# Short alternatives in the expert blocks, and a new order in the attention, of a fused attention and expert kernel

## What was changed

- The four whole forms go. A routed block's hidden part is always two splits: 256 columns, and then a second one of 256, 304 or 384 columns. Only TensorE's 16 matmuls of the second split are in alternatives; TensorE alone branches, and ScalarE and VectorE process the full second width of 384. The fifth tile of the down products stands in a short alternative of its own.
- In the attention the squares' sums of the first quarter come a head later, ahead of the scores; from g = 31 on the scores stand behind the first half of the next query product, VectorE masks them behind the next gates, and what is left over of a quarter's last tiles (gate, rank, place) is spread in another order. Three output products of the last quarter are computed for 15 of 16 heads ahead of the last head's outputs.
- At the start, the transfer of the own rows goes ahead of the first key weights, their transposes go behind the prefix's first value product, and the gates of g = 0 behind them. VectorE's clearing of buffers goes first, but for `x2T`, which goes last.

```diff
-BLOCKS += [(e, CAP // 128, [(0, CAP // 2), (CAP // 2, CAP // 2)]) for e in range(NX)]
+BLOCKS += [(e, CAP // 128, [(0, 256), (256, CAP - 256)]) for e in range(NX)]
-FORMS = [((0, 480),), ((0, 512),), ((0, 272), (272, 272)), ((0, 320), (320, 320))]
-FTILES = (4, 4, 5, 5)
+WIDTHS = (256, 304, CAP - 256)
...
     def pe_program(self, t):
...
         self.pe_v(t, 0, 0)
-        self.pe_k(t, 0)
         for i in range(4):
             self.pe_ln(t, 1, i, self.xp[3 + i])
+        self.pe_k(t, 0)
         self.pe_v(t, 1, 0)
...
                 self.pe_kt(t, g)
+                if g > 1:
+                    self.pe_ss(t, g - 2)
                 self.pe_sc(t, g)
...
                 self.pe_u(t, g)
-                if g:
-                    self.pe_ss(t, g - 1)
...
+            if g == NG - 1:
+
+                self.pe_wo(t, 4, 0, 0, 0, 15)
             self.pe_kt(t, g)
-            self.pe_sc(t, g)
+            if g == 31:
+                self.pe_ss(t, 29)
+            if q >= 2 and 1 <= h <= 3:
+                self.pe_left(t, q - 1, h, self.take)
             if h in (2, 5, 8, 11) and q < 4:
                 self.pe_ln(t, q + 1, h // 3, self.xb)
-            if q >= 2 and 1 <= h <= 3:
-                self.pe_left(t, q - 1, h, self.take)
             if g + 1 < NG:
                 self.pe_q(t, g + 1, 0)
+            self.pe_sc(t, g)
+            if g == NG - 1:
+                self.pe_wo(t, 4, 0, 1, 0, 15)
             self.pe_u(t, g)
...
+        self.pe_wo(t, 4, 0, 2, 0, 15)
         self.pe_o(t, NG - 1)
...
     def pe_hidden(self, t, b, splits):
...
+                    if s and 0 < b < NB - 1:
+
+                        with t.If(self.count > 256 + WIDTHS[0]):
+                            with t.If(self.count > 256 + WIDTHS[1]):
+                                self.pe_tail(t, b, c, wh, bk, WIDTHS[2])
+                            with t.Else():
+                                self.pe_tail(t, b, c, wh, bk, WIDTHS[1])
+                        with t.Else():
+                            self.pe_tail(t, b, c, wh, bk, WIDTHS[0])
+                        continue
...
+    def pe_tail(self, t, b, c, wh, bk, w):
+
+        for k in range(16):
+            ins = t.matmul(self.ps[:, bk, 0:w], self.wr[c % NRING][:, k * 128:(k + 1) * 128],
+                           self.xg[(b - 1) % 2][:, k, 256:256 + w], start=(k == 0), stop=(k == 15))
+        ins.then_inc(self.t_u3 if wh else self.t_h, 1)
...
+                with t.If(count[b - 1] > 512):
+                    self.pe_fifth(t, b, True)
+                last = self.free8[mark:]
+                del self.free8[mark:]
                 with t.Else():
-                    with t.If(count[b - 1] > 480):
-                        self.pe_block(t, b, 1)
-                    with t.Else():
-                        self.pe_block(t, b, 0)
...
+                    self.pe_fifth(t, b, False)
+                self.free8[mark:] = last
...
     def dve_program(self, v):
...
-            self.dve_mask(v, g)
+            if q >= 2 and 2 <= h <= 3:
+                self.dve_rank(v, 4 * (q - 2) + h)
+            if q >= 2 and 1 <= h <= 2:
+                self.dve_lg(v, 4 * (q - 2) + 1 + h)
             if g + 1 < NG:
                 self.dve_gates(v, g + 1)
-            if q >= 2 and 1 <= h <= 3:
-                self.dve_left(v, q - 1, h)
+            self.dve_mask(v, g)
             self.dve_state(v, g)
...
         self.pool_wv(p, 0, 0)
-        self.pool_wk(p, 0)
         for i in range(4):
             p.dma_start(self.xp[3 + i][:, :], self.x_own[i * 128:(i + 1) * 128, :]).then_inc(self.d_xp[3 + i], 16)
+        self.pool_wk(p, 0)
```

More of the change, by code:

```diff
@@ L449, in pe_v, with pe_wo @@
             ins.then_inc(self.t_v, 1)
-    def pe_wo(self, t, q, tt, dg):
-        b = self.take(t, ("wo", q, tt, dg), (self.v_y1, wo_count(q, tt, dg)))
-        for f in range(16):
+    def pe_wo(self, t, q, tt, dg, f0=0, f1=16):
+        if f0 == 0:
+            t.wait_ge(self.d_wo, 256)
+            t.wait_ge(self.a_sq, 16 * (q - 1) + f1)
+            self.take(t, ("wo", q, tt, dg), (self.v_y1, wo_count(q, tt, dg)))
+        b = self.bank["wo", q, tt, dg]
+        for f in range(f0, f1):
             ins = t.matmul(self.ps[:, b, :], self.ob[:, f, tt * 128:(tt + 1) * 128],
                            self.wo[:, f, dg * 512:(dg + 1) * 512], start=(f == 0), stop=(f == 15))
-        ins.then_inc(self.t_wo, 1)
+        if f1 == 16:
+            ins.then_inc(self.t_wo, 1)
     def pe_x2(self, t, n, take):
@@ L489, in pe_wo_block @@
             for dg in range(4):
-                self.pe_wo(t, q, tt, dg)
+                self.pe_wo(t, q, tt, dg, 15 if (q, tt) == (4, 0) and dg < 3 else 0)
                 if dg == 0 and tt >= 2:
@@ L656, in pe_ffn, with pe_hidden @@
         for b in range(NB):
+            if 0 < b < NB - 1:
+                self.count = count[b - 1]
+            self.pe_hidden(t, b, BLOCKS[b][2])
             if b == 0:
[L658 to L662, removed]
+                t.wait_ge(self.v_flag, 1)
+                count = [t.value_load(self.rows[0:1, e:e + 1]) for e in range(NX)]
+            if b < NX:
+                self.pe_xg(t, b)
+            self.pe_down(t, b)
+            if 0 < b < NB - 1:
+                mark = len(self.free8)
                 with t.If(count[b - 1] > 512):
-                    with t.If(count[b - 1] > 544):
-                        self.pe_block(t, b, 3)
-                    with t.Else():
-                        self.pe_block(t, b, 2)
+                    self.pe_fifth(t, b, True)
+                last = self.free8[mark:]
+                del self.free8[mark:]
                 with t.Else():
-                    with t.If(count[b - 1] > 480):
-                        self.pe_block(t, b, 1)
-                    with t.Else():
-                        self.pe_block(t, b, 0)
[L673 to L693, removed]
+                    self.pe_fifth(t, b, False)
+                self.free8[mark:] = last
+    def pe_hidden(self, t, b, splits):
         if 0 < b < NB - 1:
@@ L716, in pe_hidden @@
                             rhs = self.s3x[s][:, :, k * 128:(k + 1) * 128]
-                        ins = t.matmul(self.ps[:, bk, 0:w], self.wr[c % NRING][:, k * 128:(k + 1) * 128],
-                                       rhs, start=(k == 0), stop=(k == 15))
-                    ins.then_inc(self.t_u3 if wh else self.t_h, step)
+                        ins = t.matmul(self.ps[:, bk, 0:w], self.wr[c % NRING][:, k * 128:(k + 1) * 128], rhs,
+                                       start=(k == 0), stop=(k == 15))
@@ L720, in pe_hidden @@
+                    ins.then_inc(self.t_u3 if wh else self.t_h, 1)
             if b == 0 and ic < 3:
                 self.pe_left(t, 4, ic + 1, self.take8)
-    def pe_down(self, t, b, rows, cols=1024):
+    def pe_tail(self, t, b, c, wh, bk, w):
+        for k in range(16):
+            ins = t.matmul(self.ps[:, bk, 0:w], self.wr[c % NRING][:, k * 128:(k + 1) * 128],
+                           self.xg[(b - 1) % 2][:, k, 256:256 + w], start=(k == 0), stop=(k == 15))
+        ins.then_inc(self.t_u3 if wh else self.t_h, 1)
@@ L725, in pe_down @@
+    def pe_down(self, t, b):
         nt, splits = BLOCKS[b][1], BLOCKS[b][2]
         t.wait_ge(self.v_g, HN[b, 7, len(splits) - 1])
-        for tt in range(nt):
+        for ic in range(8):
+            c = 24 * b + 16 + ic
+            t.wait_ge(self.d_wr[c % NRING], 16 * (c // NRING + 1))
+        for tt in range(4 if nt == 5 else nt):
             for dg in range(4):
[L729 to L754, removed]
@@ new lines, in pe_down, with pe_y @@
+                self.pe_y(t, b, tt, dg)
+    def pe_y(self, t, b, tt, dg):
+        n = YN[b, tt, dg]
+        if b == 0:
+            freed = (self.v_z, n)
+        elif b < NB - 1:
+            m = (b - 1) * 10 + tt * 2 + dg // 2 + 1
+            freed = (self.v_eo, m) if dg % 2 else (self.a_eo, m)
+        else:
+            freed = (self.v_cmb, n - YN[NB - 2, CAP // 128 - 1, 3])
+        bk = self.take8(t, ("y", b, tt, dg), freed)
+        for ic in range(8):
+            c = 24 * b + 16 + ic
+            if 0 < b < NB - 1:
+                lhs = self.gb[:, ic, tt * 128:(tt + 1) * 128]
+            else:
+                lhs = (self.g3 if b else self.g0)[tt // 4][:, ic, (tt % 4) * 128:(tt % 4 + 1) * 128]
+            ins = t.matmul(self.ps[:, bk, :], lhs, self.wr[c % NRING][:, dg * 512:(dg + 1) * 512],
+                           start=(ic == 0), stop=(ic == 7))
+        ins.then_inc(self.t_y, 1)
@@ L756, in pe_general, with pe_fifth @@
+    def pe_fifth(self, t, b, some):
+        for dg in range(4):
+            if some:
+                self.pe_y(t, b, 4, dg)
+                continue
+            m = (b - 1) * 10 + 8 + dg // 2 + 1
+            bk = self.take8(t, ("y", b, 4, dg), (self.v_eo, m) if dg % 2 else (self.a_eo, m))
+            c = 24 * b + 16
+            t.matmul(self.ps[:, bk, 0:8], self.gb[:, 0, 0:128], self.wr[c % NRING][:, 0:8],
```

(110 more changed lines are left out.)

12 lines of the change are left out of this document (3 added, 9 removed).

## What the kernel has to compute

```python
# attention, 16 heads of 128, chunks of 64
xn = layernorm(x)
q = silu(xn @ Wq.T);  f = sigmoid(xn @ Wk.T);  log_f = log_sigmoid(f);  v = xn @ Wv.T
k = 1 - exp(log_f);   A = cumsum(log_f) within a chunk
scores = tril((q * exp(A)) @ (k * exp(-A)).T)
o = scores @ v + (q * exp(A)) @ S
S = exp(A_last) * S + (k * exp(A_last - A)).T @ v
x = x + rmsnorm(o, norm_w) @ Wo.T
# experts: 8, the best 2 of a token, hidden size 1024, and one shared expert
xf = layernorm(x);  weights, idx = top_k(softmax(xf @ gate_w.T), 2)
y = sum over the two experts of weight * ((silu(xf @ w1.T) * (xf @ w3.T)) @ w2.T)
z = (silu(xf @ ws1.T) * (xf @ ws3.T)) @ ws2.T
x = x + y + z
```

## Where the time went without the edit

| | |
|---|---|
| time, median of 3 runs | 2540.66 us (2531.3 to 2705.84) |
| the profiled execution's own time | 2528.58 us |
| span, slowest of 8 cores | 2527.0 us (2481.8 to 2527.0) |
| TensorE busy | 2262.4 us, 90% |
| VectorE busy | 1055.5 us, 42% |
| ScalarE busy | 710.4 us, 28% |
| hidden products of routed experts, busy | 488.7 us |
| idle before them | 80.0 us, of it "issue" 76.7 us |

### Its profile

How to read it: one execution, slowest core, us unless ns; L and a number is a source line. 1 busy time by engine, 2 the same in 40 slices (tenths; PEclk the granted TensorE clock), 3 DMA queues, 4 the chain that set the end, 5 groups by cost and what they waited for, 6 DMA issues and landing times.

```text
span 2527.0 us, 41508 instructions; the slowest of 8 cores (2481.8 to 2527.0 us)
## 1 busy us (share of the span) xinstructions
PE 2262.4 (90%) x14499; PEld 1310.4 (52%) x14656; DVE 1055.5 (42%) x2142; ACT 710.4 (28%) x1332; POOL 323.8 (13%) x539
## 2 busy tenths in 40 slices
PE   5898999888997999989899999799599879989997
PEld 4555555455544655455444466356256534455443
DVE  5656665666556655555551222021011202111367
ACT  3444442345415553334312102021021202111000
POOL 1111110021101110011111010111011111110331
PEclk8999999999998999999899999899799989989999
DMA  6979887687747876686689698989988696995998
GB/s 101 186 165 214 173 167 176 173 158 128 129 137 172 146 128 119 206 167 121 116 243 225 155 234 159 182 180 178 232 154 176 141 189 144 202 214 119 221 302 320
DMA packets 110734, 445.42 MB, mean 176 GB/s; under 512 B 12416, under 2 KB 12432, under 8 KB 100368
## 3 DMA queue, kind: packets, MB, share of 16 engines
q0 software_dynamic: 76640, 278.47, 62.7%
q1 hardware_dynamic: 33840, 163.59, 18.3%
HBM read 577.84 MB, written 109.05 MB: 272 GB/s over the span
## 4 chain that ended last, share of the span: by engine, by line
PE 67%; DVE 9%; DMA 9%; issue 9%; ACT 5%; DVEq 1%; POOL 0%; ACTq 0%; SPq 0%; POOLq 0%
PE ps L717 24%; PE ps L752 13%; PE ps L446 10%; PE ps L454 7%; PE ps L420 6%; PE ps L431 5%; DVE FW L1101 3%; DMA out<-acc 2%; PE ps L644 1%; DMA gg<-eo,idx 1%; DMA xb<-x_own 1%; DVE Tt L1154 1%; DMA xp<-x_own 1%; DMA out<-y 1%; DMA acc<-y1d 1%
## 5 line engine op out<-in xcount | busy, mean ns | idle before, releaser
L717 PE MATMUL ps<-xg,wr 128*128 128x320 bf16 (+3 forms) x3066 | 488.7, 323 | 80.0 <-issue 76.7
L717 PEld LDWEIGHTS ps<-xg,wr 128*128 128x128 bf16 x3072 | 302.6, 99 | 265.1 <-issue 90.2
L431 PE MATMUL ps<-xT,wq 128*128 128x512 bf16 x978 | 254.7, 402 | 16.3 <-DVE lg L1185 9.8
L1414 DVE TENSOR_TENSOR gb<-sil,ps 128x320 bf16<-128x320 bf16 (+3 forms) x96 | 51.6, 538 | 507.7 <-PE ps L717 507.7
L1580 POOL DMA_DIRECT2D wr<-w_t x240 | 128.0, 546 | 958.2 <-PE ps L717 582.8
L752 PE MATMUL ps<-wr,gb 128*128 128x512 bf16 (+2 forms) x1128 | 247.5, 379 | 3.4 <-issue 1.3
L446 PE MATMUL ps<-wv,xT 128*128 128x256 bf16 x2048 | 232.0, 275 | 3.5 <-ACT xT L808 2.0
L420 PE MATMUL ps<-xT,wk 128*128 128x512 bf16 x983 | 224.4, 380 | 8.7 <-DVE qt L1166 5.0
L454 PE MATMUL ps<-wo,ob 128*128 128x512 bf16 x996 | 225.1, 381 | 2.8 <-issue 0.4
L1025 ACT ACTIVATE sil<-ps 128x320 bf16<-128x320 f32 (+3 forms) x128 | 64.8, 507 | 545.2 <-PE ps L717 535.2
L446 PEld LDWEIGHTS ps<-wv,xT 128*128 128x128 bf16 x2048 | 199.6, 99 | 29.0 <-issue 4.2
(11 more groups left out here) (159 smaller groups left out, 2427.7 us busy)
## 6 DMA issues: line engine op xcount, KB each, us to landing
wr<-w_t POOLq DMA_DIRECT2D x240, 512.0 KB, 19.5
wv<-wv_t POOLq DMA_DIRECT2D x64, 512.0 KB, 8.7
wk<-wk_t POOLq DMA_DIRECT2D x64, 512.0 KB, 10.1
wq<-wq_t POOLq DMA_DIRECT2D x64, 512.0 KB, 7.4
xs<-x2T SPq DMA_DIRECT2D x40, 512.0 KB, 15.0
y1d<-y SPq DMA_DIRECT2D x20, 1024.0 KB, 5.5
xst<-xs SPq DMA_DIRECT2D x40, 512.0 KB, 18.9
eo<-eos SPq DMA_DIRECT2D x40, 512.0 KB, 4.2
```

Of the source, the lines that this page charges most:

```text
L431: ins = t.matmul(self.ps[:, b, :], self.wq[i % 2][:, k * 128:(k + 1) * 128], self.xT[q % 2][:, k, :], start=(k == 0), stop=(k == 15))
L717: ins = t.matmul(self.ps[:, bk, 0:w], self.wr[c % NRING][:, k * 128:(k + 1) * 128], rhs, start=(k == 0), stop=(k == 15))
L1414: v.tensor_tensor(dst, self.sil[n // step % 2][:, 0:w], self.ps[:, self.bank[1, b, ic, s, f], 0:w], OP.mult).then_inc(self.v_g, step)
```

## Expected

TensorE, busy 90% of the span, was taken to bound the kernel. Terms of -80 + 14 + 25 - 40 - 6 - 2 = -89 us led from 2540.66 to about 2452 us; predicted 2455 us, range 2405 to 2535.

## Timing with the edit

Change in run time: -3.5%.

The changed kernel takes 2447.49 us (median of 4 runs, 2444.39 to 2503.89) against 2538.36 us before: a ratio of 0.9647, 95% interval [0.9622, 0.9673], which is 90 us off 2538.

The account below looks back on a forecast made before the run.

Parts of the forecast that it names:

- The main term: Ahead of the expert blocks' hidden products: waits are instruction fetch after long jumps; groups of 16 matmuls shorten them, about -80 us.
- the next form lay close by: Block change at 1906.81 in the expert blocks: no gap there, explained by a short distance to the next form.
- The columns: Routed blocks' hidden part: 480 columns become 512, 3 to 4 us on each of three; 544 become 560, 2 to 3; +14 us.
- The branches: 128 new places with branches on TensorE in the expert blocks: a guess of 0.2 us each, +25 us.
- The prediction's way to a slower kernel: Short jumps on TensorE each cost a drained queue or new fetch, 1.5 us, 128 times: 190 us, about 2620; slower chance 0.14.
- The attention and the start: Reordered attention -40 us, own rows and a value product earlier at the start -6, last head's gap filled with output products -2.
- Perhaps half: Attention: reordered scores, sums and gates reach perhaps half of 94 us of TensorE waits; some only move; -40 us.

## Looking back

### Why the prediction was right, and which of its terms were not

The prediction was a sum: 80 us saved by short jumps, 14 us lost to more columns, 25 us to 128 branches, 40 us saved in the attention, 8 at its start and end, together -89 us. Measured were -90 us. The main term was right in mechanism, and in size for the core it was read from. The agreement of the sum is luck: four smaller terms were off and cancel, and the slowest core, which sets the time, changed. Core 2, from which the sum was read, was the slowest before and gained 97 us of its span; core 5, the slowest after, gained 39.

**The main cause: TensorE no longer waits for instructions after far jumps.** Before, TensorE stood still ahead of the hidden products for 83.0 us in all on core 2: 12.5, 27.7, 24.8, 11.5 and 6.3 us ahead of five blocks that it reached by one to four jumps over whole forms, and 0.3 us within a hidden part; after, 5.4 us are left. The prediction read these waits as instruction fetch, and for the long ones the runs show it: at the other block changes of this core TensorE waits for 1.8 us at most, and in the waits of 27.7 and 12.5 us the 16384-byte packets of its instruction queue start in pairs, 7.5 to 9 us apart. On the eight cores it was 57 to 83 us before and 5 to 11 after. With only the expert blocks changed the kernel gained 68 us; with only the start and the attention changed, 25 us, and its waits of up to 28.5 us stayed. That the jumps are the reason, and not weights that land late, was shown by adding jumps to the changed kernel: one never-taken alternative of 1100 matmuls ahead of each block cost 24 us (one execution), three of them 157 us (2604.1 us against 2447.5), with waits of 12.5 to 21.0 us. The two more jumps cost 8.3 us each, and the packets start in pairs some 8 us apart in these waits too. In the kernel before, the number of far jumps orders the waits over all cores: none with no jump, a median of 1.3 us with one, 7.9 with two, 13.7 with three, 24.8 with four. The prediction named "the next form lay close by" as the reason for the place without a gap; it has no far jump at all, as the form of 480 columns is the last of its block and that of 640 the first of the next. The price of a far jump here: about 3 us for a single one, and 8 for each further one.

**The columns: +14 us forecast, about -3 on the core it was worked out for.** The step counted the blocks of 480 and 544 columns that grow and left out those of 640 that shrink. Core 2 had three blocks of 640; after, two of them run with 256 + 304 columns. Sixteen matmuls take 1.75 us at 256 columns and 2.07 at 304 in the chain of waits, so such a block takes 16 x (1.75 + 2.07) = 61 us where it took 69.6; three blocks of 480 grow by 4 us each (16 x 3.50 = 56.0 against 256 x 0.203 = 52.0, from 242 matmuls in 49.16 us), and one of 544 by 1.6. On the other cores the eight blocks together change by -112 to +64 columns, an estimate of -12 to +7 us from the 54.9 us of a block of 512.

**The branches: +25 us forecast, next to nothing measured, but with a cliff right behind.** In the chain a first split of 1.75 us begins at 1458.04 and the second at 1459.78: no gap at the branch. All "issue" in the hidden products is 5.4 us on this core. No run shows a cost of 0.2 us a branch, nor the 1.5 us of a drained queue or a new fetch at each. The price was sought in the wrong place: what cost time in the runs was not the branch, but the program that is fetched and not executed. With one more alternative of 256 columns, which changes no work at all, the kernel lost 53 us, in waits of up to 2.6 us at nearly every 16 KB fetch, one in 6.6 us. The kernel before needed a fetch only every 12 to 15 us there, the changed one every 7. The program explains the two figures: before, a pair of splits had the 32 matmuls that are executed, now it has 16 + 3 x 16 = 64, and the 13.5 us between two fetches have become 7.1. With the fourth alternative it has 80, which would want a fetch every 5.4 us (an estimate, 13.5 x 32 / 80), and they come every 5.9 us at the closest, 6 to 7 as a rule. The prediction's way to a slower kernel, a fetch at each of the 128 places, was thus the right danger with the wrong trigger. In the changed kernel the fetches leave 5 to 11 us of waits on a core, in the one with a fourth alternative 63.0 us on its slowest (41.4 + 21.6).

**The attention and the start: -48 us forecast, -25 measured.** On core 2 the first routed block began 28 us earlier, of which 21 had been gained when the first quarter's output projection began (384.7 against 406.0 us). There the squares' sums no longer wait, and TensorE takes up the own rows' value product at 46.0 in place of 51.3 us, though its waits for the normalized rows, which the change at the start was to shorten, are 24.1 us where they were 20.7. The last three quarters together gained 6 us. TensorE's waits there moved: over the whole span, for the queries at the scores from 29.6 to 8.0 us, but for the keys at the transposes from 21.7 to 28.2, and 12.8, 12.0 and 9.3 us came up for the selection, the transposed keys and the copy of the normalized rows. "Perhaps half" of the listed waits was too much. That those of the last three quarters hang on VectorE's and ScalarE's chain, which TensorE meets a little later in its order, is a reading of the two traces; which of the reorderings did what was not tried.

**A term that was missing: the rest of the kernel feels the faster blocks.** Over the routed blocks the busy share of the DMA engines rose from 0.88 to 0.99 on core 2, as nearly the same bytes (149.6 MB before, 148.8 after) are moved in 774 us in place of 857, and over this core's whole span a weight buffer lands after 31.2 us instead of 19.5. TensorE now waits for weights at the down products (5.5 us on core 2, up to 14.3 us on others, nothing before), and VectorE waits in the last block for gathered rows. Before:

```profile
DVE acc L1397 <- DMA gg<-eo,idx: 10.8, 4, 5.3
DVE y L1397 <- DMA gg<-eo,idx: 5.8, 1, 5.8
```

After:

```profile
DVE acc L1416 <- DMA gg<-eo,idx: 22.5, 3, 11.1
DVE y L1416 <- DMA gg<-eo,idx: 19.9, 2, 17.0
```

VectorE mixes the gathered rows between the products of the last hidden part, so those products come late (the last one ends at 2353.5 us), and TensorE stands still for 11.5 us, until 2354.6, ahead of the last down products. The last block takes 198 us in place of 184. Core 2 is the extreme: over the eight cores the last block changed by between -10 and +14 us, +5 in the mean. That the slower transfers are the cause is read from the two traces and was not tried by itself.

### What to carry to other kernels

Count far jumps, not branches: several in a row on the engine that sets the time cost some 8 us each here, all but the first, which cost about 3, and the profile shows them only as "issue". Short alternatives avoided that here as long as little program was passed over: with three of 16 matmuls, one of them taken, 5 to 11 us of waits were left on a core, with four 63.0 us on the slowest. Compare how fast the engine walks through its program, skipped parts included, with how often the instruction queue starts a packet (here every 7.1 to 7.3 us in the one and 6.6 us in the other). In this kernel, whose DMA engines were 88% busy in these blocks, a part of the gain came back as later landings. Read such a sum on more than one core: the core that was slowest before need not be it afterwards.

### What the runs showed of the hardware that was not expected

- Instructions of TensorE arrive in 16384-byte packets. In the first routed block of the kernel with a fourth alternative, where TensorE waited at nearly every one, they started every 6.6 us, with the DMA engines' busy share at 1.00 (1455 to 1520 us). A packet itself took about 1 us in the records of that core (0.9 to 1.9); what fills the rest of the 6.6 us, the records do not show.
- The short alternatives that are not taken, of 16 matmuls each, are fetched all the same: 4096 instructions more, none of them executed more, made 187 packets of 170. The long ones are not, or only in part: eight alternatives of 1100 matmuls and as many weight loads, 17600 instructions that are never executed, made 184 to 186, about two packets a jump.
- One far jump cost 3 us a block, two more 8.3 us each. In the kernel before, the places with a single one waited 1.3 us in the median; one of the 21 waited 11.5 us (core 2, behind a block of 512 columns), and why stays open.
- After waits of 19.2 and 15.5 us (three far jumps, core 0) the first 16 matmuls of 256 columns took 3.57 us instead of 1.91 in the timeline, with a granted clock of 0.50 in the windows 1491.0 to 1495.3 and 1609.0 to 1613.0, against 1.00 from 1496.0 to 1500.0. Behind the first of them the second split began 3.36 us after the first in place of 1.75, and took 2.49 us in place of 2.23, so this wait cost some 2 us more than its length. The granted clock over the routed blocks of core 2 was 0.95 before and 1.00 after.
